# A graph layer on one core: the order of work in each engine's slot, the head, and the matmuls that open a node layer

**Trace summary.** The page is one execution under the profiler, slowest core; times in us unless marked ns, Lnnn a source line. Parts: engine busy times, 40 slices in busy tenths (PEclk is TensorE's granted clock), DMA queues, the critical chain, the costliest instruction groups (busy, mean ns, idle before and its releaser), DMA issues.

```text
span 532.9 us, 9818 instructions
## 1 busy us (share of the span) xinstructions
PE 474.0 (89%) x3214; PEld 376.2 (71%) x3258; DVE 320.5 (60%) x804; ACT 290.3 (54%) x734; POOL 355.9 (67%) x382
## 2 busy tenths in 40 slices
PE   6939689899899899899899899899899899899884
PEld 5829467677677777677677677677677677677683
DVE  2314766676577477467567566567567657657623
ACT  0437756565556456555655465455556555655432
POOL 6667777777777777777777777777777777760000
PEclk9978989999999899999999999899999999999996
DMA  7988634645554465445455635544465446440000
GB/s 272 311 199 233 157 87 112 161 94 146 129 137 106 115 157 141 102 126 154 99 141 127 158 94 138 124 135 118 114 158 127 116 124 153 112 115 13 6 6 14
DMA packets 45333, 68.41 MB, mean 128 GB/s; under 512 B 10298, under 2 KB 32224, under 8 KB 42784
## 3 DMA queue, kind: packets, MB, share of 16 engines
q1 hardware_dynamic: 31960, 41.10, 29.6%
q0 software_dynamic: 11904, 24.40, 19.1%
q10 hardware_dynamic: 1416, 2.23, 1.4%
HBM read 62.49 MB, written 5.21 MB: 127 GB/s over the span
## 4 chain that ended last, share of the span: by engine, by line
PE 80%; ACT 7%; issue 5%; DVE 3%; ACTq 2%; DMA 2%; SPq 0%; DVEq 0%
PE ps L549 32%; PE ps L535 18%; PE ps L562 14%; PE ps L537 3%; PE ps L592 2%; ACT dist L698 2%; DVE ps L924 2%; ACTq L671 2%; DMA dst_b<-dst_rows 2%; PE ps L588 1%; PE ps L582 1%; PE ps L597 1%; ACT xgt L716 1%; PE ps L589 1%; PE ps L480 1%
## 5 line engine op out<-in xcount | busy, mean ns | idle before, releaser
L407 POOL DMA_INDIRECT xg<-table_src,idx x356 | 338.8, 952 | 114.8 <-issue 105.4
L549 PE MATMUL ps<-pick,x_part 128*128 128x512 bf16 x781 | 183.3, 380 | 6.8 <-DVE pick L938 4.6
L725 ACT ACTIVATE z_low<-ps 128x512 f32<-128x512 f32 x104 | 62.0, 597 | 171.8 <-DVE ps L924 138.3
L549 PEld LDWEIGHTS ps<-pick,x_part 128*128 128x128 bf16 x825 | 80.9, 98 | 82.8 <-issue 5.2
L535 PE MATMUL ps<-rhs,lhs 128*128 128x128 f32 x832 | 123.5, 284 | 11.8 <-ACT xgt L716 10.2
L535 PEld LDWEIGHTS ps<-rhs,lhs 128*128 128x128 f32 x832 | 109.6, 199 | 14.0 <-ACT lhs L704 12.2
L924 DVE TENSOR_TENSOR ps<-ps,xg 128x512 f32<-128x512 f32 x89 | 62.2, 699 | 93.1 <-PE ps L535 90.3
L562 PEld LDWEIGHTS ps<-oh,h_sb 128*128 128x128 f32 x832 | 107.9, 192 | 12.5
L562 PE MATMUL ps<-oh,h_sb 128*128 128x96 f32 x832 | 106.9, 271 | 0.0
L938 DVE TENSOR_SCALAR pick<-src_b,pcol 128x512 bf16<-128x512 int16 x275 | 86.1, 369 | 0.0
L704 ACT ACTIVATE lhs<-dist 96x512 f32<-96x512 f32 x104 | 65.5, 630 | 30.4 <-PE ps L572 23.3
(11 more groups left out here) (99 smaller groups left out, 319.1 us busy)
## 6 DMA issues: line engine op xcount, KB each, us to landing
dst_b<-dst_rows SPq DMA_DIRECT2D x26, 768.0 KB, 5.4
lhs<-in_eT SPq DMA_DIRECT2D x26, 256.0 KB
xg<-table_src,idx POOLq DMA_INDIRECT x356
rhs<-table_dst SPq DMA_DIRECT2D x104, 48.0 KB
table_src<-room SPq DMA_DIRECT2D x6, 256.0 KB
table_dst<-room SPq DMA_DIRECT2D x6, 256.0 KB, 4.2
out_rows<-y_sb SPq DMA_DIRECT2D x25, 60.0 KB
src_b<-src_rows SPq DMA_DIRECT2D x11, 128.0 KB
```

The source lines that it names most:

```text
L407: pool.indirect_dma_start(out=xg[:, r, j * P:(j + 1) * P], out_offset=None, in_=table[:, :], in_offset=bass.IndirectOffsetOnAxis(ap=idx[:, ...
L549: mm = pe.matmul(ps[:, B_PICK, :], x_part[:, k, c, :], pick[:, q % PRING, :], start=(c == 0 and k == 0), stop=(c == TCHUNKS - 1 and k == P ...
L725: act.activation(z_low[:, n % 2, :], pre_bank(n), ACT.Copy, scale=SLOPE).then_inc(low_ready, 1)
```

**Starting point.**

| what | value |
|---|---|
| time, median of 3 runs | 537.39 us (536.21 to 542.47) |
| profiled execution, time | 534.67 us |
| profiled execution, span | 532.9 us |
| TensorE matmul busy | 474.0 us (89%) |
| GpSimd busy | 355.9 us (67%) |
| VectorE busy | 320.5 us (60%) |
| ScalarE busy | 290.3 us (54%) |
| share of TensorE on the chain that ended last | 80% |

**Task.**

```python
e_in = e_feat @ We + be + (x[src] @ Ws + bs) + (x[dst] @ Wd + bd)
e_emb = lrelu(e_in @ T1 + tb1) @ T2 + tb2
message = segment_sum(e_emb, dst, num_segments=n)
h = x @ Wpd + bpd + (message @ Wpe + bpe)
h = lrelu(h) @ P1 + pb1
h = lrelu(h) @ P2 + pb2
out = layernorm(x + lrelu(h) @ P3 + pb3)
```

**Patch.** Four things change together. In each slot ScalarE and VectorE take the layers' work ahead of the group's own, and TensorE runs `pick_rows` after `seg` and `layer` and not between `pre` and `seg`; the picks of a set begin one slot earlier. A layer opens with three matmuls: VectorE adds the spilled sums into the next slab's sums (`add_spill`), and the degree rows lie in one ring that both slabs share. The destination rows that are broadcast for the one-hots are relative to the group's window and in bfloat16. In the head, the destination rows, the first bank of the destination table and the first loads go ahead of the source table's stores, and the load of `x_rows` is issued later on ScalarE's queue.

```diff
 def picks_at(slot):
-        begin = PICKED[i - 1] if i else DIRECT
+        begin = PICKED[i - 1] - 1 if i else DIRECT
...
-        dst_rows = nc.dram_tensor("dst_rows", (EROWS, P), F32, kind="Internal").ap()
+        dst_rows = nc.dram_tensor("dst_rows", (EROWS, P), BF16, kind="Internal").ap()
...
# TensorE, layer k == 0
                     pe.matmul(o, W("Wpd"), xt_sb[:, col:col + width], start=True, stop=False)
+                    pe.matmul(o, deg_w[:, :], deg_r[:, d:d + width], start=False, stop=False)
                     if s:
-                        n, c = spill_of(s)
-                        old = 32 * count_of(s - 1)
-                        pe.matmul(o[:, 0:n], w_msg[:, :], acc[:, 1 - lane, c], start=False, stop=False)
-                        pe.matmul(o[:, 0:n], deg_w[0:old, :], deg_r[0:old, 1 - lane, c], start=False, stop=False)
-                    pe.matmul(o, deg_w[0:live, :], deg_r[0:live, lane, 0:width], start=False, stop=False)
+                        pe.wait_ge(spill_added, s)
+                    else:
+                        pe.wait_ge(acc_ready, 1)
                     pe.matmul(o, w_msg[:, :], acc[:, lane, 0:width], start=False, stop=True).then_inc(layer_mm[lane], 1)
...
# TensorE, slot
                 if n < NG:
                     pre(n)
-                for i, c in picks_at(n):
-                    pick_rows(i, c)
                 if 0 <= n - 2 < NG:
                     seg(n - 2)
...
                 for k in range(4):
                     if step_at(n, 3 + k) is not None:
                         layer(step_at(n, 3 + k), k)
+                for i, c in picks_at(n):
+                    pick_rows(i, c)
...
# ScalarE, head: the two x_rows loads
-            whole = TCHUNKS - 1
-            act.dma_start(x_rows[:, 0:whole, :], ...).then_inc(xr_in, 16)
-            act.wait_ge(cleared, 1)
-            act.dma_start(x_rows[0:NODES - whole * P, whole, :], x[whole * P:NODES, :]).then_inc(xr_tail, 16)
...
# (the same lines now stand after the copies of tab_src and srow)
...
# ScalarE, slot
+                for k in range(3):
+                    if step_at(n, 4 + k) is not None:
+                        lower_half(step_at(n, 4 + k), k)
+                if step_at(n, 3) is not None:
+                    copy_sums(step_at(n, 3))
+                if n + 1 in PICKED:
+                    copy_turned(n + 1)
                 if n < NG:
                     scale_low(n)
...
-                if step_at(n, 3) is not None:
-                    copy_sums(step_at(n, 3))
-                for k in range(3):
-                    if step_at(n, 4 + k) is not None:
-                        lower_half(step_at(n, 4 + k), k)
                 if n + 3 < NG:
                     one_hot_rows(n + 3)
-                if n + 1 in PICKED:
-                    copy_turned(n + 1)
...
# VectorE
+            def add_spill(s):
+
+                n, c = spill_of(s)
+                dve.wait_ge(acc_ready, s + 1)
+                dve.tensor_tensor(acc[:, s % 2, 0:n], acc[:, s % 2, 0:n], acc[:, 1 - s % 2, c], ALU.add).then_inc(spill_added, 1)
...
# VectorE, slot
+                for k in range(3):
+                    if step_at(n, 4 + k) is not None:
+                        layer_max(step_at(n, 4 + k), k)
+                if step_at(n, 7) is not None:
+                    statistics(step_at(n, 7))
                 if DIRECT <= n < NG and n not in PICKED:
                     add_rows(n)
+                if step_at(n, 3):
+                    add_spill(step_at(n, 3))
...
-                for k in range(3):
-                    if step_at(n, 4 + k) is not None:
-                        layer_max(step_at(n, 4 + k), k)
...
                 if n < NG:
                     leaky(n)
-                if step_at(n, 7) is not None:
-                    statistics(step_at(n, 7))
```

More of the change, by code:

```diff
@@ L149, in gnn_resnorm @@
         src_f = sb("src_f", [P, EROWS])
-        drow = sb("drow", [P, EBLOCKS, P])
+        drow = sb("drow", [P, EBLOCKS, P], BF16)
         srow = sb("srow", [P, EBLOCKS, P], I16)
@@ L157, in gnn_resnorm @@
         iota_f = sb("iota_f", [P, WIN])
-        ncol = sb("ncol", [WIN, NG])
+        ncol = sb("ncol", [WIN, 1])
         pcol = sb("pcol", [P, TCHUNKS])
@@ L172, in gnn_resnorm @@
         xgt = sb("xgt", [P, 2, GROUP])
-        dst_b = sb("dst_b", [WIN, 2, GROUPS, GROUP])
+        dst_b = sb("dst_b", [WIN, 2, GROUPS, GROUP], BF16)
         dist = sb("dist", [WIN, 2, GROUP])
@@ L181, in gnn_resnorm @@
         pick = sb("pick", [P, PRING, GROUP], BF16)
-        deg_c = sb("deg_c", [WIN, 2, P])
-        deg_r = sb("deg_r", [P, 2, SPAN])
+        deg_c = sb("deg_c", [WIN, 3, P])
+        deg_r = sb("deg_r", [P, SLAB + SPAN])
         acc = sb("acc", [P, 2, SPAN])
@@ L232, in gnn_resnorm @@
             sem(k) for k in ("pre_done", "z_ready", "low_ready", "h_ready", "seg_done"))
-        acc_ready, deg_mm, deg_ready = sem("acc_ready"), sem("deg_mm"), sem("deg_ready")
+        acc_ready, spill_added, deg_mm, deg_ready = (
+            sem(k) for k in ("acc_ready", "spill_added", "deg_mm", "deg_ready"))
         (layer_mm, layer_low, layer_out, xslab_ready, stats_done, var_done, sd_done, rstd_done, y_ready, y_out) = (
@@ L324, in _ @@
                 sp.dma_start(xt_sb[:, c], xT[:, c]).then_inc(xt_in[k], 16)
-            load_edges(0)
-            load_edges(1)
             sp.wait_ge(drow_copied, 1)
@@ L331, in _ @@
             sp.dma_start(dst_rows[EROWS - ELEFT:EROWS, :], drow[0:ELEFT, EBLOCKS - 1, :]).then_inc(drow_stored, 16)
+            load_edges(0)
+            sp.wait_ge(drow_stored, 32)
+            load_dst(0)
+            sp.wait_ge(td_copied, 1)
+            store_bank(sp, table_dst, tab_dst, 0).then_inc(td_first, 16)
             for b in range(TBANKS):
@@ L334, in _ @@
                 store_bank(sp, table_src, tab_src, b).then_inc(ts_stored, 16)
[L335 to L339, removed]
             sp.wait_ge(td_first, 16)
             load_windows(0)
+            load_edges(1)
+            load_dst(1)
             load_windows(1)
@@ L357, in _ @@
                     load_dst(b)
-                if n + 6 in PICKED[:-1]:
-                    load_src(PICKED.index(n + 6) + 1)
+                if n + 7 in PICKED[:-1]:
+                    load_src(PICKED.index(n + 7) + 1)
                 b = n // GROUPS + 1
@@ L418, in _ @@
                                base=0, pattern=[[-1, P]], channel_multiplier=1).then_inc(ident_done, 1)
-            pool.iota(ncol[:, :], [[-SHIFT, NG]], base=0, channel_multiplier=-1,
+            pool.iota(ncol[:, :], [[0, 1]], base=0, channel_multiplier=-1,
                       allow_small_or_imprecise_dtypes=True).then_inc(iota_done, 1)
@@ L469, in _, with dst_bank @@
             pe.wait_ge(ident_done, 1)
[L470 to L473, removed]
+            pe.wait_ge(rel_step, 2)
+            turn_rows(B_LAYER, rel[:, :, :].rearrange("p n j -> p (n j)"))
             pe.wait_ge(wsrc_copied, 1)
+            pe.wait_ge(b_in, 48)
+            pe.wait_ge(bias_sum, 2)
+            pe.wait_ge(ones_done, 1)
+            pe.matmul(ps[:, B_PICK, P:2 * P], bsum[:, 1:2].to_broadcast([P, P]), W("T1"), start=True, stop=False)
+            pe.matmul(ps[:, B_PICK, P:2 * P], ones[0:1, :], br_sb[0:1, 0, :], start=False, stop=True).then_inc(c_mm, 1)
+            def dst_bank(b):
+                wait(pe, td_copied, b - 1)
+                for c in chunks(b):
+                    mm = pe.matmul(ps[:, B_SEG + b % 2, (c % 4) * P:(c % 4 + 1) * P], xt_sb[:, c * P:(c + 1) * P],
+                                   w_dst[:, :], start=True, stop=True)
+                mm.then_inc(td_mm, 1)
+            pe.wait_ge(rest_copied, 1)
+            pe.wait_ge(xt_in[0], 16)
+            dst_bank(0)
             for b in range(TBANKS):
@@ L482, in _ @@
                 mm.then_inc(ts_mm, 1)
[L483 to L489, removed]
                 if b == 1:
+                    pe.wait_ge(src_float, 1)
+                    turn_rows(B_IOTA, src_f)
+                if b == 3:
                     pe.wait_ge(wrest_in, 16)
-                    pe.wait_ge(rest_copied, 1)
                     o = ps[:, B_LAYER + 1, :]
@@ L498, in _ @@
                     pe.matmul(o[WIN:P, 3 * P:4 * P], wet_sb[:, :], W("T1"), start=True, stop=True).then_inc(rest_mm, 1)
[L499 to L504, removed]
+            for b in range(1, TBANKS):
+                dst_bank(b)
             pe.wait_ge(bad_done, 1)
@@ L571, in turn_degrees @@
                     wait(pe, y_ready[s % 2], s // 2)
-                pe.transpose(layer_bank(s)[:, 3 * P:3 * P + WIN], deg_c[:, s % 2, :], ident[0:WIN, 0:WIN]).then_inc(deg_mm, 1)
+                pe.transpose(layer_bank(s)[:, 3 * P:3 * P + WIN], deg_c[:, s % 3, :], ident[0:WIN, 0:WIN]).then_inc(deg_mm, 1)
             def layer(s, k):
@@ L578, in layer @@
                 if k == 0:
-                    col, live = column_of(s), 32 * count_of(s)
-                    pe.wait_ge(acc_ready, s + 1)
```

(79 more changed lines are left out.)

**Effect.** Change in run time: -6.7%.

| | before | after |
|---|---|---|
| time, median of 4 runs | 536.80 us (531.09 to 542.47) | 498.13 us (496.80 to 503.32) |
| ratio of the times | | 0.9331, 95% interval 0.9221 to 0.9440 |
| span of the profiled execution | 532.9 us | 496.4 us |
| last gather issued | 476.5 us | 475.4 us |
| last gathered group added | 513.6 us | 478.2 us |

The kernel is faster by 6.7%, or 36 us. The experiments were timed in other sessions, each beside the kernel before, whose median there was 538.69, 540.96 or 535.29 us; ratios are to the kernel before of the same session. Some runs were disturbed, and slower at a lower clock: the ratios leave them out, so that they are not the quotients of the medians, and of the last experiment only the lowest time is left, its profile being of a disturbed run.

A forecast was written before the change was run, and what follows sets the result against it. TensorE was taken to bound the loop, busy for 89% of the span; 19 us of waits plus 10 us of matmuls, head 0, make 29 us off 537.4, about 509 us, 498 to 523 in 8 cases of 10.

The forecast's parts named there:

- picks in every slot: Slots without picks: giving every slot some picks, run last, would leave TensorE work while ScalarE and VectorE answer.
- The 19 us: TensorE's loop: some 19 of 23.9 us of waits would go, with copy and layer work first on ScalarE and VectorE.
- The waits named: TensorE's waits for the picked group's copied rows and the previous layer's leaky ReLU: 10.2 + 9.0 + 4.7 = 23.9 us.
- The 10 us of matmuls: Layers after the first: two of five opening matmul pairs leave, 0.2 us each, 0.4 x 25 = 10 us of TensorE time.
- Their room: GpSimd's gathers, the next bound: last issued at 476.5 us, last group added at 513.6, so about 35 us can be taken.
- The head: Before the loop: TensorE waits 7.2 us for the first turned rows; earlier destination rows help, but the gain counted is 0.
- The feared block of ScalarE: In the head: the late load of `x_rows` may block ScalarE, so the head's gain was counted as 0.
- The rival: Each layer's last opening matmul waits for ScalarE's copy, then VectorE's add: 2 us in 26 layers, about 560 us; slower 0.04.

The follow-up runs named there:

- the last experiment: The kernel before with the new head alone, and with three of four blocks gathered from the ninth gathered group on: 526.81 us at the lowest.

**Why the prediction was right, and where its sum was not.**

The prediction was 509 us, 498 to 523, by three terms: 19 us of TensorE's waits that finished work first on ScalarE and VectorE would end, 10 us of removed matmuls, nothing from the head. The measured 498.1 us lies at the very low end of that range, and the terms did not add up as written: the order was worth more, the matmuls gave nothing that shows, and GpSimd's gathers set the end.

- **The main cause, the order in which ScalarE and VectorE take their work.** The prediction named it, together with picks in every slot and picks last on TensorE; only the first carries the gain. With the new head but the old order the kernel took 0.9926 of the time before, with the new order as well 0.9350: 31 of the 36 us gained (26 of 36.5 by the profiled spans). With TensorE's picks, the picks' start and the degree buffers all as before, and only ScalarE and VectorE reordered, the kernel took 490.0 us where the same with the old order took 526.8 at the lowest (both with a fourth of the later gathers left out), and TensorE waited for nothing from 60 to 460 us. The picks at the end of TensorE's slot are worth 2.7 us at most (490.3 against 487.6), which the runs do not resolve; without the reordered engines they cost some 149 us (675.7 against 526.8, with the picks' earlier start and the third degree buffer also in, which in the new order changed nothing that the runs resolve).
- **The 19 us were sized too low, though the rows did what was said.** The waits named went from 23.9 to 4.7 us, 19.2 less. But the loop with the old order is idle for more than the list: of 454.8 us between the first and the last gathered add TensorE is busy for 423.7, so 31.1 are idle; among the rest are 6.2 us of waits for the degree rows. With ScalarE and VectorE reordered, and a fourth of the later gathers left out, 3.9 of 419.1 are idle: 27 us less, and TensorE's busy time for the same matmuls is 8.5 us less. With all gathers in place (and five matmuls) 13.0 us stay idle, 18.1 less, and the busy time is 7.8 less. Of these 7.8 us, 6 lie in the matmuls of `pre` (148.4 and 142.5 us over the span), none in the picks. Part of it is the clock: with the old order the `pre` of a picked group that follows two waits (1.19 and 0.87 us) takes from 169.6 to 173.1 us, with a granted clock of 0.65 from 168 to 172, that is partly at the lower of TensorE's two levels (1.2 and 2.4 GHz); another takes from 89.0 to 91.0 us after two such waits, at 1.00. The Trainium skill's page "TensorE: Matmul & The Clock Gate", section "What's actually happening", says that an idle array falls back to half clock; in these traces some waits of 1 to 2 us are followed by the lower level and others are not. How the rest divides between the clock and the modelled ends of matmuls stays open.
- **The 10 us of matmuls were priced about rightly and were not gained.** With the gathers lightened the two pairs cost 12.5 us (487.6 against 475.1). In the kernel itself, putting them back gave 499.1 against 498.1 us, less than the runs resolve. The step that failed is that the whole gain would fit ahead of the gathers. Their room was judged well, 35 us, but the order and the head alone used it up. The last gather is issued at 475.4 us, as before (476.5), and the last add follows 2.75 us later, not 37; leaving out a fourth of the later gathers takes the kernel after from 498.1 to 475.1 us. The order's gain is cut by the same bound.
- **The head was counted as 0 and gives about 4 us by itself** (ratio 0.9926, 0.9875 to 0.9978; 8.6 us by two profiled spans). The first `pre` starts at 32.5 us, not 39.1. The feared block of ScalarE by the late load of `x_rows` was there, 4.9 us, but ScalarE starts on the destination rows at 25.8 us without a wait, where before it waited 7.9 us for them, until 32.3. Whether the head still gives anything with the new order is open: the table gathers start at 29.1 us, before at 29.5, and a run with the old head and the new order was not made.
- **The rival, 2 us per layer for ScalarE's copies and the new add, did not come**: TensorE waits for the add twice, 1.4 us in all. The wait for ScalarE's copy of the degree rows grew from 6.2 to 11.3 us, and is 2.8 us when a fourth of the later gathers is left out.
- Two terms were too low (order, head), one was not gained (matmuls), and that the bound which stopped them all lies just inside the range, whose low end is 498, is luck.

Why the order matters so much: an engine takes its instructions one after the other, so work whose input is long there still stands behind an instruction that waits. With the old order ScalarE's step of a layer stood behind `z_low` of the slot's own group, hence behind VectorE's add and TensorE's `pre` of the same slot. The Trainium skill's page "PSUM — Partial Sum Buffer", section "Engine vs sequencer instructions", says that ScalarE's and VectorE's queues are strictly first in, first out; the trace agrees, with the layer's step `low` starting right after `z_low` in the old order (305.41 after 304.92 us) and 1.6 us ahead of it in the new (303.74 and 305.37 us).

**What to carry to other kernels.**

In a software pipeline, let each engine start its slot with the work whose inputs came in an earlier slot, and only then take what depends on this slot's first matmul; a fill-in like the picks on the engine that is the bound covers such a wait, and must stay in front of it as long as the wait is there (picks last without that order: 675.7 us, against 526.8). When a change speeds up the bound, add up the next engine's start, its time per item and its count first: the gaps of 0.30 us between gathers count as work (0.944 + 0.30 us, 356 times, is 443 us; from the first to the last it took 446), and no speed of TensorE ends the loop before them. Price a removed instruction with the second bound lifted, or its gain looks like none.

**What the runs showed of the hardware that was not expected.**

- Waits of one to two microseconds can cost more than their length. With the picks last and ScalarE and VectorE in the old order the kernel took 188 us more than with the new order (675.7 against 487.6). In its loop TensorE is idle for 135 us where the other is idle for 6, and busy for 470 us where the other is busy for 411, at a mean granted clock of 0.933 (0.984 in the other); 36 of these 59 us lie in the picks. After one wait of 1.74 us nine picks take 3.79 us, where nine take 2.11 at a granted clock of 1.00; from 311 to 319 us the mean is 0.79. Not every such wait does this: in the kernel after, waits of 1.77 and 1.69 us are followed by granted clocks of 0.68 and 0.66 (263 to 267 and 318 to 323 us), waits of 1.75 and 1.43 us by 1.00 (389 to 397 and 423 to 431 us).
- The small load of the last 53 rows of `x_rows` (26.5 KB) held ScalarE's queue for 8.70 us in the kernel before, behind the load of 3,072 other rows, and for 4.80 us when it was issued later; the other loads of that queue took 0.36 to 0.89 us to issue. What held it the runs do not show.
